# High and low V side by side in one 512-column PV matmul, with two residual adds

**Profiler page.** How to read it: one execution, slowest core, us unless ns; L and a number is a source line. 1 busy time by engine, 2 the same in 40 slices (tenths; PEclk the granted TensorE clock), 3 DMA queues, 4 the chain that set the end, 5 groups by cost and what they waited for, 6 DMA issues and landing times.

```text
span 1554.0 us, 30480 instructions
## 1 busy us (share of the span) xinstructions
PE 1463.9 (94%) x11032; PEld 1417.9 (91%) x11032; DVE 990.9 (64%) x2482; ACT 478.6 (31%) x1096; POOL 44.6 (3%) x42
## 2 busy tenths in 40 slices
PE   5799998999899997999979999899997999999998
PEld 5799988999899997999979999799997999999998
DVE  5667665675666665666656666567665676676564
ACT  3323323233242331423314232232321423233232
POOL 3000000000000000000000000000000000000000
PEclk9899999999999999999999999999998999999999
DMA  4606143051440515307152070421605216050520
GB/s 163 134 21 129 57 96 92 15 127 59 104 90 17 137 40 105 89 17 132 45 112 82 23 157 21 110 77 35 144 22 116 71 39 141 22 130 29 91 69 21
DMA packets 124067, 123.56 MB, mean 80 GB/s; under 512 B 4880, under 2 KB 123664, under 8 KB 123920
## 3 DMA queue, kind: packets, MB, share of 16 engines
q1 hardware_dynamic: 123920, 121.54, 33.6%
HBM read 103.69 MB, written 17.83 MB: 78 GB/s over the span
## 4 chain that ended last, share of the span: by engine, by line
PE 75%; DVE 12%; issue 7%; ACT 3%; DMA 1%; DVEq 1%; SPq 0%; ACTq 0%
PE ps_acc L842 6%; PE ps_u L757 6%; PE ps_u L759 6%; PE ps_u L758 6%; PE ps_acc L846 6%; PE ps_acc L844 6%; PE ps_pv L759 4%; PE ps_pv L758 4%; PE ps_pv L757 4%; PE ps_s L757 4%; PE ps_s L759 4%; PE ps_s L758 4%; PE ps_ring L779 4%; DVE hid L597 3%; PE ps_ring L757 3%
## 5 line engine op out<-in xcount | busy, mean ns | idle before, releaser
L757 PE MATMUL ps_u<-xt_hi,up_hi 128*128 128x256 f32 x1024 | 297.4, 290 | 35.6 <-issue 35.6
L842 PE MATMUL ps_acc<-dn_hi,h_hi 128*128 128x256 f32 x1024 | 297.1, 290 | 17.7 <-DVE h_lo L605 11.8
L458 ACT ACTIVATE h_hi<-hid 128x512 fp32r<-128x512 f32 x256 | 161.1, 629 | 438.2 <-DVE hid L597 435.9
L758 PE MATMUL ps_u<-xt_lo,up_hi 128*128 128x256 f32 x1024 | 294.1, 287 | 0.0
L759 PE MATMUL ps_u<-xt_hi,up_lo 128*128 128x256 f32 x1024 | 293.9, 287 | 0.0
L844 PE MATMUL ps_acc<-dn_lo,h_hi 128*128 128x256 f32 x1024 | 290.1, 283 | 0.0
L846 PE MATMUL ps_acc<-dn_hi,h_lo 128*128 128x256 f32 x1024 | 290.0, 283 | 0.0
L605 DVE TENSOR_TENSOR h_lo<-hid,h_hi 128x512 fp32r<-128x512 f32 x256 | 176.9, 691 | 121.3 <-ACT h_hi L458 117.3
L597 DVE SCALAR_TENSOR_TENSOR hid<-ps_u,gates 128x512 f32<-128x512 f32 x256 | 176.1, 688 | 103.6 <-PE ps_u L759 93.7
L757 PEld LDWEIGHTS ps_u<-xt_hi,up_hi 128*128 128x128 f32 x1024 | 200.5, 196 | 41.1 <-issue 36.8
L842 PEld LDWEIGHTS ps_acc<-dn_hi,h_hi 128*128 128x128 f32 x1024 | 196.4, 192 | 24.1 <-DVE h_lo L605 15.1
(11 more groups left out here) (95 smaller groups left out, 2452.3 us busy)
## 6 DMA issues: line engine op xcount, KB each, us to landing
gates<-gate_scratch SPq DMA_DIRECT2D x128, 512.0 KB, 12.2
xres<-in_x SPq DMA_DIRECT2D x64, 256.0 KB, 2.8
out<-xres SPq DMA_DIRECT2D x64, 256.0 KB, 4.2
xp<-in_x SPq DMA_DIRECT2D x15, 1024.0 KB, 5.6
gates<-in_keys SPq DMA_DIRECT2D x1, 1024.0 KB, 7.7
gates<-in_values SPq DMA_DIRECT2D x1, 1024.0 KB, 9.9
gate_scratch<-gate_t SPq DMA_DIRECT2D x16, 64.0 KB, 1.5
xp<-in_x SPq DMA_DIRECT2D x1, 768.0 KB, 5.0
```

What stands on the lines that cost most here:

```text
L458: return nc.scalar.activation(to, of, ACT.Copy)
L757: nc.tensor.matmul(out_ap, s_hi, m_hi, start=(m == 0), stop=False)
L758: nc.tensor.matmul(out_ap, s_hi, m_lo, start=False, stop=False)
L842: nc.tensor.matmul(ps_acc[:, t], hi, dn_hi[:, hc], start=first, stop=False, skip_group_check=True)
```

**Old kernel.**

| | before |
|---|---|
| median of three runs, us | 1552.77 |
| time of the profiled execution, us | 1556.1 |
| its span, us | 1554.0 |
| TensorE matmul busy | 1463.9 us, 94% |
| TensorE weight load busy | 1417.9 us, 91% |
| VectorE busy | 990.9 us, 64% |
| ScalarE busy | 478.6 us, 31% |
| mean granted TensorE clock | 0.98 of full |
| matmuls into `ps_pv` | 3 x 576, mean 283 ns |
| VectorE adds from `ps_pv` to `xres` | 128, mean 484 ns |

**Task.**

```python
xn = _layernorm(x)
q, k, v = xn @ Wq, xn @ Wk, xn @ Wv
scores = einsum('bqe,bke->bqk', q, k) / sqrt(256)
weights = softmax(where(causal, scores, -inf))
attn = einsum('bqk,bke->bqe', weights, v)          # 256 columns
# experts: 16 experts of width 64, the top 4 of each token by sigmoid, normalised
ffn = sum(selected * sel_val, over the chosen experts)
x = x + attn + ffn
```

**Modification.**

`v_hi` and `v_lo` become the two halves of one tensor `v`, so that one matmul with `pt_hi` as weights takes 512 columns and writes high times high into the first half of the bank and high times low into the second. The low part of the weights is multiplied by the high V as before, into the first half. VectorE then makes two adds to the residual, one from each half, and the second waits for the first. `UPDATES`, the order of the writes to `xres` by which semaphore values are counted, gets an entry for each second add.

```diff
--- before.py
+++ after.py
@@ -100,8 +100,14 @@
 
 
 
-UPDATES = [("attn", 0), ("attn", 1), ("attn", 2), ("moe", 0), ("attn", 3), ("attn", 4), ("attn", 5),
-           ("attn", 6), ("moe", 1), ("attn", 7), ("moe", 2), ("moe", 3)]
+UPDATES = []
+for _i in range(NT):
+    if _i == 3:
+        UPDATES += [("moe", 0)]
+    if _i == 7:
+        UPDATES += [("moe", 1)]
+    UPDATES += [("attn", _i), ("attn low", _i)]
+UPDATES += [("moe", 2), ("moe", 3)]
 NUPD = len(UPDATES)
 
 
@@ -200,7 +206,7 @@
         xres = sb("xres", [P, NT, D])
         xt_hi, xt_lo = (sb(f"xt_{s}", [P, 2, DC, S], F32R) for s in ("hi", "lo"))
         q_hi, q_lo = (sb(f"q_{s}", [P, DC, S], F32R) for s in ("hi", "lo"))
-        v_hi, v_lo = (sb(f"v_{s}", [P, 2, NT, D], F32R) for s in ("hi", "lo"))
+        v = sb("v", [P, 2, NT, 2, D], F32R)
 
         prob = sb("prob", [P, S])
         pt_hi, pt_lo = (sb(f"pt_{s}", [P, NT, P], F32R) for s in ("hi", "lo"))
@@ -257,7 +263,7 @@
 
         ps_s = psum("ps_s", [P, 2, 512])
         ps_ring = [psum(f"ps_ring{i}", [P, 512])[:] for i in range(2)] + [ps_s[:, i] for i in range(2)]
-        ps_pv = psum("ps_pv", [P, 512])
+        ps_pv = psum("ps_pv", [P, 2, D])
         ps_acc = psum("ps_acc", [P, 2, D])
         ps_u = [psum(f"ps_u{i}", [P, 2, BLK]) for i in range(2)]
 
@@ -472,7 +478,7 @@
                     ins = copy(pt_hi[:, 4 * j:4 * j + n].rearrange("p a b -> p (a b)"), bank[:, 0:n * P])
                 elif kind == "V":
                     t = job[1]
-                    copy(v_hi[:, to, t], bank[:, 0:D])
+                    copy(v[:, to, t, 0], bank[:, 0:D])
                     ins = nc.scalar.activation(e_logit[:, t], bank[:, D:VW], ACT.Exp, scale=-1.0)
                 else:
                     o, s = job[1] % 2, job[1] // 2
@@ -581,7 +587,7 @@
                     src = bank[:, 0:n * P]
                 elif kind == "V":
                     t = job[1]
-                    lo, src, hi = v_lo[:, to, t], bank[:, 0:D], v_hi[:, to, t]
+                    lo, src, hi = v[:, to, t, 1], bank[:, 0:D], v[:, to, t, 0]
                 else:
                     o, s = job[1] % 2, job[1] // 2
                     at = (slice(None), o, slice(s * 512, (s + 1) * 512))
@@ -620,7 +626,10 @@
                 if i % 2 == 0:
                     dve.wait_ge(xres_in[i // 2], q.at(16, 16))
                 xs = xres[:, i]
-                nc.vector.scalar_tensor_tensor(out=xs, in0=ps_pv[:, 0:D], scalar=row_inv[:, i:i + 1],
+                nc.vector.scalar_tensor_tensor(out=xs, in0=ps_pv[:, 0], scalar=row_inv[:, i:i + 1],
+                                               in1=xs, op0=ALU.mult, op1=ALU.add).then_inc(x_updates, 1)
+                dve.wait_ge(x_updates, q.update(("attn", i)))
+                nc.vector.scalar_tensor_tensor(out=xs, in0=ps_pv[:, 1], scalar=row_inv[:, i:i + 1],
                                                in1=xs, op0=ALU.mult, op1=ALU.add).then_inc(x_updates, 1)
 
             def row_max(q, i):
@@ -809,9 +818,13 @@
             def attend(q, i):
                 pe.wait_ge(ring_free, q.filled(("PT", i, i // 4)))
 
-                pe.wait_ge(x_updates, q.update(("attn", i - 1)) if i else q.at(NUPD, 1))
-                three(ps_pv[:, 0:D], [(pt_hi[:, kt], pt_lo[:, kt], v_hi[:, q.par, kt], v_lo[:, q.par, kt])
-                                      for kt in range(i + 1)]).then_inc(pv_full, 1)
+                pe.wait_ge(x_updates, q.update(("attn low", i - 1)) if i else q.at(NUPD, 1))
+                for kt in range(i + 1):
+                    nc.tensor.matmul(ps_pv[:], pt_hi[:, kt], v[:, q.par, kt], start=(kt == 0), stop=False,
+                                     skip_group_check=True)
+                    ins = nc.tensor.matmul(ps_pv[:, 0], pt_lo[:, kt], v[:, q.par, kt, 0], start=False,
+                                           stop=(kt == i), skip_group_check=True)
+                ins.then_inc(pv_full, 1)
 
             def up(q, u):
                 pe.wait_ge(h_ready, q.at(NU, u + 1))
```

**Outcome.** New time over old: 1.0078, so slower.

The changed kernel takes 1568.71 us as the median of ten runs (1566.02 to 1571.88); the kernel before takes 1556.08 us over ten runs beside it (1552.12 to 1564.65). The ratio is 1.0078, with a 95% interval of 1.0058 to 1.0099: slower by 0.8%, and above the predicted range. The ratios in this document are not quotients of the two medians and can differ from them by up to 0.0013. The profiled execution took 1568.54 us.

What follows compares the result with a forecast made beforehand. TensorE, busy 94% of the span, was taken to bound the kernel. 1552.8 - 4.6 (merging) + 9.6 (last add of a row) + 1.5 (step 7) = 1559.3 us, put at 1557.5 us, range 1548 to 1566 us.

Steps and rivals of the forecast that it cites:

- VectorE's second add to the residual: On VectorE, 128 new adds; each was to cost 0.64 us of the queue, eight times a period.
- the row's last attention tile: Behind the last add of a row: no slack, 0.64 us into TensorE's wait in fifteen periods, 9.6 us.
- step 7: In attention, late in a period: perhaps 0.1 us of the new add comes through, about 1.5 us in total.
- back to back: VectorE from last add to `ps_acc`: expert choice, gated units and statistics leave no slack; TensorE already waits 0.41 us.
- steps 1 to 5: Within attention, forecast for 1 to 6: VectorE waits some tenths for scores, transposes and units, which should swallow the new add.
- The merging: On TensorE, 576 pairs of 256-column matmuls become 512-column ones: 8 ns saved each, 4.6 us in all.
- the tail: End of a period, behind the last add: some delay met by attention's earlier end and VectorE's gaps; 1559.3 became 1557.5 us.

**Why the prediction missed.**

The prediction was 1557.5 us, with 1548 to 1566 us as its range, and slower by over 0.5% had a chance of 0.33. The kernel took 1568.71 us, 1.0078 times before.

**The main cause is VectorE's second add to the residual, as the prediction named it, and it arrives in full.** With the second add put on top of the three old matmuls the kernel took 1567.94 us against 1557.17 (1.0077), and its trace shows 11.4 us more inside the 14 looped periods. The prediction had 9.6 us behind the row's last attention tile and 1.5 us for step 7, 11.1 us in all.

**That this sum came so near is in part luck: the place, the price and the count of the adds that matter were off, and the errors cancelled.** The prediction put 0.64 us for an add, and in fifteen periods all of it into one wait of TensorE, the one for `ps_acc` late in the period. It took the 0.16 us between the end of an instruction and a dependent one from another pair of instructions; the second add starts 0.04 us after the first one's end. An add so delays VectorE's next work by 0.53 us (0.93 us from the first add to what follows, 0.40 before). In the period that was read, the new waiting falls in three places: 0.32 us at the last `attend`, whose `pt_lo` stands behind the second add of the tile before; 0.43 us at a `down` that had not waited and that needs the gated unit `h_lo` from VectorE; and only 0.11 us at the one for `ps_acc`. The prediction called VectorE's work between the last add and `ps_acc` back to back and passed over the `down` in between. The wait for `ps_acc` stands in 14 periods, and the last two periods together grew by only 0.2 us with the second add alone. In steps 1 to 5 VectorE's gaps did swallow the second add: with the three old matmuls their intervals moved by less than 0.02 us.

**The merging was nearly right.** 8 ns a pair, 4.6 us in all, were foreseen. With the merged matmul and a single add, the low half being left out of the residual, the trace shows 3.6 us less inside the 14 looped periods, 7 ns a pair, and 0.2 us less in each of the last two: 4.0 us. The kernel as a whole gained nothing by it (1.0009 times before, 0.9985 to 1.0033), for the reason that follows.

**The step that failed first: the back edges of the loop were not in the sum.** The loop runs seven turns of two periods; the prediction added up what happens inside a period and had no term for the six returns to the loop's start. They cost 5.0 us more in the changed kernel's trace. TensorE stops there for 3.5 to 8.9 us, until a block of its code has come: in each of 48 stops, over eight traces, it started again 1.5 to 2.2 us after the end of the last code packet. Taking 144 instructions out of a turn moved the code blocks; one now arrives together with the small copy of the gates, which lands after 2.3 us or more instead of 1.5, so the 3 MB load starts 0.7 to 1.4 us later and more of it is left at the stop. That it is this load that holds the last code packet up is argued: what is shown is that the stops lengthen when the load alone is moved. Three runs show the effect apart from the rest. The kernel before, with nothing but its code shifted, had 8.1 us more at the back edges. The kernel before, with only the load issued 0.70 us later, took 1.0025 times as long (1.0011 to 1.0039), each stop being 0.77 us longer. The changed kernel with 48 semaphore increments ahead of the loop, which move the block away from the copy, took 1.0054 times before, with 1.0 us more than before at the back edges instead of 5.0, and 7.5 us inside instead of 7.6. The Trainium skill, in "Runtime: NRT & Kernel Launch", section "Instruction fetch mechanics", says that a taken branch to a block that isn't held forces its fetch before anything can go on. The traces agree with a stop at every one of the six back edges, 33 to 47 us together, that ends behind a code packet.

**The second step that failed: the sum was shaded without a row for it.** The terms gave 1559.3 us and the forecast was put at 1557.5, because the tail "will be met" by the earlier end of the attention and by gaps. The earlier end was already in the 4.6 us, and what gaps took in one place came out in another: the periods grew by 11.4 us in place of 11.1.

**The starting point was low.** 1552.77 us was the median of three runs; ten gave 1556.08 us. From there the measured parts, 11.4 - 3.6 + 5.0 = 12.8 us, give 1568.9 us. Of the 11.2 us between forecast and result 3.3 are this start, 1.8 the shading and 5.0 the back edges; most of what is left is the merging's smaller saving and the second add's larger cost. The range of 18 us had room for errors in its two terms, but not for a third term and a low start.

**What to carry to other kernels.**

- A matmul twice as wide saves only the fixed part, 7 ns here; an operation on the engine that drains it costs half a microsecond of queue. Ask what the saving does to the consumer, and follow its delay through the next two or three waits, not to one.
- In a looped kernel the time at the back edge is a term of its own. Look for "issue" waits at the loop's first instruction, and at what data is in flight then. A change of the instruction count alone can move it by several microseconds, so compare two kernels period by period before giving a small difference to the edit.
- Measure the stretches between fixed instructions. Where the edit did not touch them they repeat here within 0.03 us for a unit, averaged over 14 periods, while ten runs of the kernel before spread over 12.5 us.

**What the runs showed of the hardware.**

- Code comes in packets of 16 KB on queue 8. A packet takes 0.9 to 2.2 us. In the 21 periods of three kernels (the changed one, the one with a single add, the one before with 112 increments) in which such a packet falls on the copy of 64 KB, the copy lands after 2.3 to 3.2 us; where none does, it takes 1.5 us (1.6 and 1.8 us in two periods). In 44 of the 48 stops the last packet before TensorE goes on has ended before the last of the gates has landed, so it does not have to wait for the whole load.
- The stops at the back edge lengthen when the load starts later: with the load alone 0.70 us later they were 0.77 us longer each. In four traces with the load at its early place the stops add up to 33.3, 35.6, 36.8 and 38.9 us, in four with it late to 40.2, 42.5, 43.0 and 46.7 us. Single stops of one trace differ by up to 4.5 us with the load at the same place; why stays open.
- After a stop TensorE often runs at the lower clock for a while. The windows of the kernel after, four microseconds each, around the stop at 620 us (busy us and count by engine, then the granted clock, the DMA share and GB/s):

```profile
620.00:624.00 4.00, 0.01 (x1) 0.00 (x0) 0.69 (x1) 0.00 (x0) 0.00 (x0) 1.00 0.87 198
624.00:628.00 4.00, 0.00 (x0) 0.00 (x0) 0.00 (x0) 0.00 (x0) 0.00 (x0) 0.61 0.36 96
628.00:632.00 4.00, 3.90 (x19) 3.91 (x20) 0.69 (x1) 0.12 (x1) 0.00 (x0) 0.53 0.31 85
```

  TensorE's timeline right behind the same stop:

```profile
628.47 0.42 PE L767 MATMUL ps_u<-xt_lo,up_hi 128*128 128x256 f32 x1
628.69 0.42 PE L768 MATMUL ps_u<-xt_hi,up_lo 128*128 128x256 f32 x1
```

  The granted clock is 1.00 at first, 0.61 of full on the average of the idle stretch and 0.53 behind it: it fell from 2.4 to 1.2 GHz while the engine stood still, and matmuls of 256 columns start 0.22 us apart behind the stop (628.69 - 628.47) instead of 0.12.
- Semaphore increments on TensorE at the head of its program are not a free filler: 112 cost 10.2 us and 144 cost 12.8 us, about 0.09 us each. Whether it is the increments or the arrival of their code that costs this is not told apart. The 48 put into an idle stretch cost 0.5 us.
- What is argued and not shown: that the spread between runs of one kernel, 1550 to 1565 us, comes from these stops, of which single ones differ by up to 4.5 us in one trace.
